# Splitting the feed-forward weights of the last layer during the experts instead of ahead of the feed-forward

**Trace summary.** One profiled execution on the slowest core, in us unless ns is written; L12 is line 12 of the kernel. 1 busy time (PEld: TensorE's weight loads), 2 busy tenths in 40 slices (PEclk: granted clock), 3 DMA queues, 4 the chain that ended last, 5 costly groups with the idle time before them and its releaser, 6 DMA issues. The chain is left out here.

```text
span 1899.5 us, 28279 instructions
## 1 busy us (share of the span) xinstructions
PE 1457.6 (77%) x9626; PEld 863.8 (45%) x9655; DVE 947.8 (50%) x2077; ACT 566.5 (30%) x932; POOL 214.8 (11%) x167
## 2 busy tenths in 40 slices
PE   8597978699950599999244557989799709999998
PEld 4265756355540487778223421333334204444444
DVE  2444543233347244444748648656573265546363
ACT  2032233221134233333110120545354562222221
POOL 0000000000057100000524100000000030000000
PEclk9598989889965799999656675999898959999999
DMA  4914210103047111111510075040400040000000
GB/s 147 171 41 46 29 18 1 45 11 117 6 140 276 54 40 39 36 41 34 181 34 1 1 144 102 1 52 6 56 1 1 31 173 1 12 0 11 0 11 11
DMA packets 55418, 100.53 MB, mean 53 GB/s; under 512 B 7005, under 2 KB 42790, under 8 KB 53158
## 3 DMA queue, kind: packets, MB, share of 16 engines
q1 hardware_dynamic: 46502, 85.76, 19.3%
q0 software_dynamic: 3072, 8.39, 1.3%
q10 hardware_dynamic: 5760, 5.25, 0.8%
HBM read 73.88 MB, written 25.17 MB: 52 GB/s over the span
## 5 line engine op out<-in xcount | busy, mean ns | idle before, releaser
L1984 DVE CUSTOM_DVE_ANT_0 c_masked<-c_bank,c_mask_q 128x512 f32<-128x512 f32 x256 | 170.3, 690 | 84.6 <-PE c_bank L1861 83.6
L2185 PE MATMUL f_bank<-f_low,f_wh 128*128 128x512 bf16 x512 | 194.0, 379 | 1.1
L2185 PE MATMUL f_bank<-f_high,f_wh 128*128 128x512 bf16 x492 | 186.5, 379 | 5.6 <-DVE f_low L2262 5.6
L1960 ACT ACTIVATE c_probs<-c_pair 128x1024 f32<-128x1024 f32 x128 | 128.8, 1023 | 136.9 <-PE c_pair L1890 136.9
L1861 PE MATMUL c_bank<-c_ks,c_qs 65*128 65x512 f16 x256 | 113.9, 448 | 34.3 <-PEq L47 19.4
L1298 PE MATMUL e_h<-e_xh,m_wh 128*128 128x128 f16 x640 | 128.7, 224 | 0.0
L1298 PE MATMUL e_h<-e_xl,m_wh 128*128 128x128 f16 x640 | 126.2, 220 | 0.0
L1298 PE MATMUL e_h<-e_xh,m_wl 128*128 128x128 f16 x640 | 126.0, 220 | 0.0
L2260 DVE CAST f_high<-f_hf 128x512 bf16<-128x512 f32 x96 | 44.4, 462 | 144.8 <-ACT f_hf L2241 143.7
L645 DVE TENSOR_REDUCE a_mx<-a_bank 128x4 f16<-128x512 f32 (+2 forms) x192 | 82.3, 466 | 63.3 <-PE a_bank L491 61.1
L1350 ACT ACTIVATE e_hf<-e_h,e_b_in 128x128 f32<-128x128 f32 x320 | 91.4, 370 | 75.0 <-PE e_h L1298 75.0
(11 more groups left out here) (369 smaller groups left out, 2932.6 us busy)
## 6 DMA issues: line engine op xcount, KB each, us to landing
g_raw<-in_moe_w SPq DMA_DIRECT2D x32, 512.0 KB, 4.8
s_raw<-in_ffn_w SPq DMA_DIRECT2D x9, 1024.0 KB, 4.9
x_slots<-x_zeros SPq DMA_DIRECT2D x1, 5120.0 KB, 16.9
e_xt<-x_slots SPq DMA_DIRECT2D x40, 128.0 KB, 2.0
y_slots<-e_y ACTq DMA_DIRECT2D x40, 128.0 KB, 1.7
a_qs<-q_parts SPq DMA_DIRECT2D x16, 256.0 KB, 10.5
a_ks<-k_parts SPq DMA_DIRECT2D x16, 256.0 KB, 12.1
c_qs<-q_parts SPq DMA_DIRECT2D x16, 256.0 KB, 11.3
```

The source lines that it names most:

```text
L1960: act.activation(probs[:, n % 2, 2 * (p % 2):2 * (p % 2) + 2, :], pair[p % 2][:, :, :], ACT.Exp).then_inc(exp_done.sem, 1)
L1984: dve.tensor_tensor_reduce(masked[:, u % 2, :], banks[u % 2][:, :], mask_q[:, t, :], 1.0, MASKED, ALU.add, ALU.max, mx[:, t, h:h + 1]).the ...
L2185: last = pe.matmul(out, stationary, moving, start=first and n == 0, stop=last_one and n == len(pairs) - 1)
```

**Old kernel.**

- median of three runs: 1898.69 us
- the profiled execution, its own time: 1901.25 us
- span in the profile: 1899.5 us
- mean granted TensorE clock: 0.852
- TensorE busy: 1457.6 us (77%)
- VectorE busy: 947.8 us (50%)
- ScalarE busy: 566.5 us (30%)
- GpSimd busy: 214.8 us (11%)
- moved by DMA: 100.53 MB, mean 53 GB/s

**Task.**

```python
x = layernorm(x + dilated_attention(x))
x = layernorm(x + two_way_attention(x, ctx_1024))
x = layernorm(x + mixture_of_experts(x))          # W_in (8, 256, 1024), W_out (8, 1024, 256), gelu
x = layernorm(x + recurrence(x))
x = layernorm(x + masked_cross_attention(x, ctx_1024, mask))

def tlin(x, w, s):                                # w: -1, 0 or 1
    return einsum('bsi,oi->bso', x, w) * s
h = silu(tlin(x, w1_w, w1_s)) * tlin(x, w2_w, w2_s)      # 256 -> 1024
h = gelu(tlin(h, h1_w, h1_s), approximate=False)         # 1024 -> 1024
h = gelu(tlin(h, h2_w, h2_s), approximate=False)         # 1024 -> 1024
x = layernorm(x + tlin(h, w3_w, w3_s))                   # 1024 -> 256
```

**Change tried.** The split moves into the experts' stage. SyncE loads the f32 weights in 32 pieces of 704 columns, GpSimd rounds and subtracts, SyncE stores both halves to device memory, and VectorE joins the low halves into one tile with a bitwise or, one piece in each tile of tokens. The one number that says whether a low half is not zero is formed at the end of the experts and at the start of the next stage. The high halves of the first three matrices are loaded during the attention (3.1 MB in one transfer, where two f32 pieces of 1 MB were), the other high halves (2.6 MB) and all low halves (5.8 MB) at the start of the feed-forward, whose second hidden layer waits for the former. `split_weights` and its stage are gone.

```diff
@@ experts @@
             sp.dma_start(b_in[:, :], w["moe_b_in"]).then_inc(b_loaded, 16)
-            with sp.Fori(0, SLOT_TILES // 2) as two:
+            for half in range(2):
+                load_x(half, half)
+            for half in range(2):
+                load_x(2 + half, half)
+                load_piece(half, half)
+            with sp.Fori(2, PIECES // 2 + 1) as two:
                 for half in range(2):
-                    j = two * 2 + half
-                    sp.wait_ge(x_low.sem, x_low.at(j, 1))
-                    sp.dma_start(xt[:, half, :], x_slots[bass.ds(j * P, P), :]).then_inc(x_loaded[half].sem, 16)
+                    load_x(two * 2 + half, half)
+                    store_piece(two * 2 + (half - 4), half)
+                    load_piece(two * 2 + (half - 2), half)
+            with sp.Fori(PIECES // 2 + 1, SLOT_TILES // 2) as two:
+                for half in range(2):
+                    load_x(two * 2 + half, half)
...
+        @block.gpsimd
+        def _(pool):
+            with pool.Fori(0, PIECES // 2) as two:
+                for half in range(2):
+                    n = two * 2 + half
+                    wait_first(pool, raw_loaded[half].sem, raw_loaded[half].at(two, 16), k["passed"])
+                    pool.wait_ge(raw_stored[half].sem, raw_stored[half].at(two, 32))
+                    wait_first(pool, widened.sem, widened.at(n, 1), k["passed"])
+                    pool.tensor_copy(raw_high[:, half, :], raw[:, half, :]).then_inc(raw_cast.sem, 1)
+                    wait_first(pool, raw_cast.sem, raw_cast.at(n, 1), k["passed"])
+                    pool.tensor_tensor(raw_low[:, half, :], raw[:, half, :], raw_high[:, half, :], ALU.subtract).then_inc(raw_left.sem, 1)
...
+            def widen(n, half):
+                dve.wait_ge(widened.sem, widened.at(n, 2))
+                dve.wait_ge(raw_left.sem, raw_left.at(n, 1))
+                dve.tensor_tensor(widest[:, :], widest[:, :], raw_low[:, half, :].bitcast(I32), ALU.bitwise_or).then_inc(widened.sem, 1)
...
+            def both(two, pieces):
                 for half in range(2):
                     keep_y(two * 2 + (half - 2), half)
                     x_rest(two * 2 + (half + 1), 1 - half)
                     split_h(two * 2 + half, half)
+                    if pieces:
+                        widen(two * 2 + (half - 2), half)
...
+            dve.tensor_scalar(widest[:, :], widest[:, :], 0x7FFF7FFF, None, ALU.bitwise_and).then_inc(widened.sem, 1)
...
+            dve.tensor_scalar(seen[:, :], widest[:, :], 0, None, ALU.not_equal).then_inc(rest_ready, 1)
...
+            dve.tensor_reduce(halves["rest"][:, 0:1], seen[:, :], AX.X, ALU.max)
@@ gather_and_norm @@
+            pe.matmul(banks[0][:, 0:1], k["ones"][:, :], halves["rest"][:, 0:1], start=True, stop=True).then_inc(all_ready, 1)
+            pe.wait_ge(all_kept, 1)
...
+            dve.tensor_copy(halves["inexact"][0:1, 0:1], banks[0][0:1, 0:1]).then_inc(all_kept, 1)
@@ masked_attention @@
-            for n in range(EARLY):
-                sp.dma_start(k["early"][:, n, :], w["ffn_w"][:, n * PIECE:(n + 1) * PIECE]).then_inc(early_loaded, 16)
             row(0, 0)
+            sp.dma_start(halves["wh"][:, :], halves["high_dram"][:, 0:FFN_EARLY]).then_inc(early_loaded, 16)
+            sp.dma_start(halves["scale"][:, :, :], w["ffn_scale"]).then_inc(early_loaded, 16)
@@ feed_forward @@
-        split_weights(nc, k, w, wh, wl, scale, w3_scale, inexact)
+            sp.dma_start(wh_late[:, :], halves["high_dram"][:, FFN_EARLY:FFN_ALL]).then_inc(high_loaded, 16)
+            sp.dma_start(w3_scale[:, :], w["ffn_w3_scale"]).then_inc(high_loaded, 16)
+            sp.dma_start(wl[:, :], halves["low_dram"]).then_inc(low_loaded, 16)
...
                 for layer, name in ((1, "h1"), (2, "h2")):
                     src = (layer + 1) % 2
+                    if layer == 2:
+                        pe.wait_ge(high_loaded, 32)
```

More of the change, by code:

```diff
@@ L1233, in read_table, with experts @@
     return [eng.snap(r, min_val=0, max_val=(EXPERTS - 1) * size) for r in registers]
-def experts(nc, k, w, m, x_slots, y_slots):
+def experts(nc, k, w, m, x_slots, y_slots, halves):
     with Stage(nc) as ctx:
@@ L1265, in experts @@
         y_kept = sig("y_kept", 1)
+        raw = sb("raw", [P, 2, PIECE])
+        raw_high = sb("raw_high", [P, 2, PIECE], BF16)
+        raw_low = sb("raw_low", [P, 2, PIECE], BF16)
+        widest = sb("widest", [P, PIECE // 2], I32)
+        raw_loaded = [sig(f"raw_loaded{n}", 16) for n in range(2)]
+        raw_stored = [sig(f"raw_stored{n}", 32) for n in range(2)]
+        raw_cast, raw_left = sig("raw_cast", 1), sig("raw_left", 1)
+        widened = sig("widened", 1)
+        seen = sb("seen", [P, PIECE // 2])
+        rest_ready = ctx.semaphore("e_rest_ready")
         block = ctx.enter_context(nc.Block())
@@ L1269, in _, with load_x @@
         def _(sp):
-            sp.dma_start(b_in[:, :], w["moe_b_in"]).then_inc(b_loaded, 16)
-            with sp.Fori(0, SLOT_TILES // 2) as two:
-                for half in range(2):
-                    j = two * 2 + half
-                    sp.wait_ge(x_low.sem, x_low.at(j, 1))
-                    sp.dma_start(xt[:, half, :], x_slots[bass.ds(j * P, P), :]).then_inc(x_loaded[half].sem, 16)
+            def load_x(j, half):
+                sp.wait_ge(x_low.sem, x_low.at(j, 1))
+                sp.dma_start(xt[:, half, :], x_slots[bass.ds(j * P, P), :]).then_inc(x_loaded[half].sem, 16)
@@ new lines, in load_piece, with store_piece @@
+            def load_piece(n, half):
+                sp.dma_start(raw[:, half, :], w["ffn_w"][:, bass.ds(n * PIECE, PIECE)]).then_inc(raw_loaded[half].sem, 16)
+            def store_piece(n, half):
+                sp.wait_ge(raw_left.sem, raw_left.at(n, 1))
+                for part, dst in ((raw_high, halves["high_dram"]), (raw_low, halves["low_dram"])):
+                    sp.dma_start(dst[:, bass.ds(n * PIECE, PIECE)], part[:, half, :]).then_inc(raw_stored[half].sem, 16)
+            for n in range(2):
+                sp.sem_inc(raw_stored[n].sem, 32)
@@ new lines, in _ @@
+            with sp.Fori(PIECES // 2 + 1, SLOT_TILES // 2) as two:
+                for half in range(2):
+                    load_x(two * 2 + half, half)
+            for half in range(2):
+                store_piece(PIECES - 2 + half, half)
+            for half in range(2):
+                sp.wait_ge(raw_stored[half].sem, raw_stored[half].at(PIECES // 2, 32))
+        @block.gpsimd
+        def _(pool):
+            with pool.Fori(0, PIECES // 2) as two:
+                for half in range(2):
+                    n = two * 2 + half
[5 more added lines that the diff above has]
+                    pool.tensor_tensor(raw_low[:, half, :], raw[:, half, :], raw_high[:, half, :], ALU.subtract).then_inc(raw_left.sem, 1)
@@ L1382, in _ @@
             dve.sem_inc(y_kept.sem, 2)
+            dve.memset(widest[:, :], 0).then_inc(widened.sem, 2)
+            def widen(n, half):
+                dve.wait_ge(widened.sem, widened.at(n, 2))
+                dve.wait_ge(raw_left.sem, raw_left.at(n, 1))
+                dve.tensor_tensor(widest[:, :], widest[:, :], raw_low[:, half, :].bitcast(I32), ALU.bitwise_or).then_inc(widened.sem, 1)
             def x_rest(j, half):
@@ L1404, in _ @@
                 split_h(j, j)
-            with dve.Fori(1, SLOT_TILES // 2 - 1) as two:
+            def both(two, pieces):
                 for half in range(2):
@@ L1409, in _ @@
                     split_h(two * 2 + half, half)
+                    if pieces:
+                        widen(two * 2 + (half - 2), half)
+            with dve.Fori(1, PIECES // 2 + 1) as two:
+                both(two, True)
+            with dve.Fori(PIECES // 2 + 1, SLOT_TILES // 2 - 1) as two:
+                both(two, False)
+            dve.wait_ge(widened.sem, PIECES + 2)
+            dve.tensor_scalar(widest[:, :], widest[:, :], 0x7FFF7FFF, None, ALU.bitwise_and).then_inc(widened.sem, 1)
+            dve.wait_ge(widened.sem, PIECES + 3)
+            dve.tensor_scalar(seen[:, :], widest[:, :], 0, None, ALU.not_equal).then_inc(rest_ready, 1)
+            dve.wait_ge(rest_ready, 1)
+            dve.tensor_reduce(halves["rest"][:, 0:1], seen[:, :], AX.X, ALU.max)
             keep_y(LAST - 3, 0)
@@ L1416, in _, with gather_and_norm @@
                 keep_y(SLOT_TILES - 2 + half, half)
-def gather_and_norm(nc, k, w, m, y_slots, rot, cross, mask):
+def gather_and_norm(nc, k, w, m, y_slots, rot, cross, mask, halves):
     with Stage(nc) as ctx:
@@ L1435, in gather_and_norm @@
         added = ctx.semaphore("n_added")
+        all_ready, all_kept = ctx.semaphore("n_all_ready"), ctx.semaphore("n_all_kept")
         chain = Chain(ctx, nc, "n_chain")
@@ L1490, in _ @@
             chain.eng = dve
+            dve.wait_ge(all_ready, 1)
+            dve.tensor_copy(halves["inexact"][0:1, 0:1], banks[0][0:1, 0:1]).then_inc(all_kept, 1)
```

(57 more changed lines are left out.)

**Outcome.** The edit saved 2.3% of the run time.

| | before | after |
|---|---|---|
| median | 1898.84 us (4 runs, 1895.75 to 1902.15) | 1856.26 us (4 runs, 1852.19 to 2068.34) |
| ratio, 95% interval | | 0.9768 [0.9746, 0.9789] |
| profiled execution, its own time | 1901.25 us | 1855.70 us |
| span in the profile | 1899.5 us | 1853.7 us |
| mean granted TensorE clock | 0.852 | 0.865 |

The kernel is faster by 42.6 us. One of the four runs after was a slow one (2068.34 us, granted clock 0.70): the ratio leaves it out, the median of 1856.26 us counts it, and without it the median is 1855.70 us. The page after, its busy tenths (slices are 46.3 us now): the empty slice of PE ahead of the feed-forward has gone, and POOL is busy beside the experts, slices 15 to 19.

What follows compares the result with a forecast made beforehand. The split stage ahead of the feed-forward was taken to lie wholly on the path that sets the end, and TensorE to pace the experts: 1898.7 - 46.1 + 1.5 = 1854 us, 1847 to 1862 with 8 chances in 10.

Steps and rivals of the forecast that it cites:

- 46.1 us of this: Ahead of the feed-forward: with the split stage gone, GpSimd starts on x where ScalarE's cast started, 46.1 us saved.
- 2.6 us at most for a piece on GpSimd: Experts' stage: a 704-column cast of 0.7 us and a subtraction of 1.4 to 1.9 us fit a 6.7 us tile.
- 0.4 us on VectorE: Experts' stage: VectorE gets one or of 352 words, some 0.4 us, with room.
- the charge: Experts' stage: 1.5 us added for the tail, the extra issues and now and then a late operation.
- a tile of slack: Experts' stage: results are wanted two tiles later, so a tile of slack hides GpSimd's and VectorE's added operations.
- The strongest way to the other side: Experts: GpSimd and VectorE hold TensorE 1.7 us beyond slack per 32 pieces, adding 54 us, 1907 us; slower had chance 0.03.
- 4.5 us from GpSimd's first cast to TensorE's first weight load: Start of the feed-forward: the 4.5 us from GpSimd's start on x to the first weight load stay.
- The wait for the late half: Feed-forward: late high halves, 2.6 MB, take 14 us, wanted only after batch 0's first hidden layer; nothing waits.

**Why the prediction was right.**

**The main cause is the split stage that is no longer waited for.** The prediction said that TensorE does nothing ahead of the feed-forward while the weights are split, and that 46.1 us of this go because GpSimd can begin on x where ScalarE's first cast of weights stood. After the change GpSimd began 1.86 us behind the attention's last copy, where it had been 47.97 us: 46.1 us. So 46.1 us of wait went, of which 42.6 us arrived in the whole time. With the stage removed and none of the new work in its place the kernel took 1848.8 us, 51.0 us under the 1899.8 us of the kernel before on that chip; in the traces 45.3 us of this stand where the stage was, and 8.6 us ahead of the experts, in code that the removal does not touch.

**The new work nearly fits beside the experts.** The prediction saw GpSimd idle and VectorE half idle while TensorE sets the pace, estimated 2.6 us at most for a piece on GpSimd and 0.4 us on VectorE, in tiles of 6.7 us, and charged 1.5 us in all. The pieces took 0.78 and 1.53 us on GpSimd on average and 0.52 us on VectorE. But the charge is the term of the sum that was mis-sized: the experts' tiles became 5.2 us longer in the kernel after (258.7 to 263.9), 4.4 us longer with the new work added alone to the kernel before (which took 1908.7 instead of 1899.8 us in all), and 6.0 us shorter again, 7.5 us in the whole time, with the removal made and the work left out. Two things were missed.

- The prediction said that results are wanted two tiles later, and that a tile of slack hides the rest. It is not so at the start, where TensorE has nothing else to do between tiles 1 and 3. GpSimd's first two pieces met VectorE's casts there: 1.23 and 1.74 us instead of 0.43, TensorE 2.12 us idle, the granted clock at 0.50 behind that wait, 3.1 us lost. With GpSimd's start put behind VectorE's split of the second tile, the casts of the first two tiles took 0.43 us, the clock stayed at 1.00, the step to tile 3 fell from 8.7 to 5.0 us and the kernel took 1853.5 us instead of 1856.3, with overlapping intervals.
- TensorE's load of its table of offsets, once in four tiles, took 1.20 us instead of 0.82. It lies in no slack, as TensorE cannot know its next weights without it. The long loads are those with an issue of SyncE close to their start: 1.18 to 1.23 us in all 20 with the issue 0.08 to 0.14 us behind the load's start, 0.83 us in the two with the issue 0.6 us behind it. With the transfers alone, issued about 1 us earlier, the load took 0.82 us and the kernel 1849.3 us. No run moved the issues alone, so the cause is read from the traces.

**The strongest way to the other side did not come.** It was that GpSimd and VectorE hold each other up in each of the 32 pieces, 54 us in all. The mechanism is there, and cost 3.1 us once. Afterwards the order of waits keeps them apart: GpSimd starts a piece when VectorE has joined an earlier one (30 waits, 140.9 us), and VectorE then reads PSUM; no later cast took more than 0.43 us. This matches what the Trainium skill says in SBUF — State Buffer, section SBUF: two separate sides: VectorE (in its two-port mode or with two operands in SBUF) and GpSimd share a port pair that one of them holds for its whole instruction, while the other is fully blocked. The traces agree: both stretched casts ended 0.28 us after GpSimd's operation. Counted back from its end by its usual duration (0.43 us a cast, 0.69 a subtraction), VectorE's operation began 0.14 to 0.15 us before the recorded end of GpSimd's in all five meetings, three in the kernel after and two with GpSimd's start put later.

**The start of the feed-forward.** The prediction kept 4.5 us from GpSimd's first cast to TensorE's first weight load. It was 7.3 us, and 7.3 to 7.6 us in all five traces that have the new loads there (4.5 us before, 4.4 with only the experts' work added, 4.8 with two unused tiles). But nine slow matmuls followed, where twelve are seen before (most 0.63 us each, at 1.2 GHz instead of 2.4), and by the end the stretch was only 0.6 us longer. Why TensorE starts late is open; it coincides with the burst of 8.4 MB of halves (DMA share 0.75). The wait for the late half before the second hidden layer cost nothing, as was said: behind its start TensorE never stood longer than 2.0 us in that stage, before and after.

**The sum.** Predicted -46.1 + 1.5, measured in the two traces: -46.5 us between the experts' last tile and the split of x, +5.2 in the experts' tiles, +0.6 in the rest and -5.1 ahead of the experts. The last term was not foreseen and lies in the unchanged first attention. Two unused small tiles put first in the kernel before bring it back in the trace (the fourth batch at 353.5 instead of 358.5 us, against 353.4 after), which points at where the tiles come to lie; that kernel's median is 1897.0 against 1899.7 us, ratio 0.9989 [0.9972, 1.0006], which includes no change. So part of the 42.6 us may be this shift and not the change's idea, and it hides part of the experts' added cost. That the forecast of 1854 us came within 2.3 us of 1856.3 is therefore in part luck: a cost that was 4 us too small stood against a gain that was not foreseen.

**What to carry to other kernels.**

A preparation that everyone waits for can be worth nearly its whole length if an idle engine in a stage bound by another one can do it, even at the price of a round trip through device memory: here 23 MB of traffic cost about nothing, the stage's 46 us went, and 5 to 6 us came back. When GpSimd is given work beside VectorE, place its operations behind an event after which VectorE only reads PSUM, and look first at the start of the pipeline, where there is no slack yet. Look also at when new transfers are issued, and not only at their bytes. Before crediting a change, compare the stretches whose code is unchanged; here one of them moved by 5 us.

**What the runs showed of the hardware that was not expected.**

- The stacks of keys of the first attention landed in 12.1 and 12.3 us in the two traces without the tile of one number ahead of everything, and in 11.4 to 11.5 us in the six with it, for the same bytes. Two unused tiles alone did this, and the second of them without the tile of one number did not (12.3 us); which property of the addresses matters was not tried.
- A load of six numbers from SBUF into TensorE's registers took 0.82 us, and 1.20 us beside the new work, while no GpSimd operation was running and SyncE issued a transfer 0.1 us into it. With that issue 0.6 us into it, it took 0.83 us.
- The granted clock fell from 1.00 to 0.50 for a few us at two or three turns in seven of the eight traces, and at none in the eighth, where TensorE had just stood for 1.3 to 2.0 us: steps of 9.4 to 10.2 us instead of 7.7 to 8.4, followed by one of 5.6 us instead of 6.4 or 6.5, about 0.8 us each. Pauses of the same length at other turns were not followed by a fall. The turns differ between executions of the same kernel (tiles 9 and 13 in one, 29 and 33 in the other). At none to three falls this moves the time by up to 2.4 us between executions, by estimate.
